# A decoder layer on eight cores: first query stack picked by matmuls, rows of maxima brought in by transfers

## The chip, the cores and the metric

One Trainium2 chip, all eight NeuronCores. Each core computes the whole layer for one element of the batch of 8, and nothing is exchanged between cores. The metric is the device time in microseconds of the slowest core; the median of three runs before the change is 164.41 us (164.2 to 164.41). TensorE is called PE here, VectorE DVE, ScalarE ACT, GpSimd POOL, and SyncE SP.

## The reference, cut to what matters

The layer has three parts, each with a residual and a layer norm: linear attention on x, softmax cross attention of x on a context, and a gated feed-forward with low-rank experts. The change lies in the second part, 16 heads of 16 features, 512 queries by 512 keys:

```python
q = _split_heads(query @ Wq.T + bq)
k = _split_heads(key @ Wk.T + bk)
v = _split_heads(value @ Wv.T + bv)
scores = jnp.einsum('bhqd,bhkd->bhqk', q, k) / np.sqrt(HEAD_DIM)
attn = jax.nn.softmax(scores, axis=-1)
out = jnp.einsum('bhqk,bhkd->bhqd', attn, v)
```

It also touches the low-rank weights of the feed-forward (`ffn_B`), whose split and placing are moved.

## The kernel before, in words

**Stacks.** Queries and keys are held as sums of three bf16 parts (high, middle, low). For each head, six products of parts are stacked over the contraction: `QS` and `KS` have 6 x 16 = 96 rows (`ROWS`) per head, so one bf16 matmul gives scores of near fp32 precision. The parts lie with 128 features on the partitions, and the stacks need 16 features of a head on 16 partitions, so the stacks are written by transfers from SBUF to SBUF, issued by SP: `stack_K` (L347, six transfers of 256 KB) and `stack_Q` (L353, six of 128 KB for each half c of the heads). They stand in one queue, the keys first.

**Maxima.** The softmax needs each query's row maximum. There are 64 score tiles of 128 queries x 512 keys (16 heads, four tiles each). PE computes a tile into one of two PSUM banks (`max_scores`, L1085; the first six, `EARLY`, are computed another way, L1077, by fp32 matmuls of the query projection against a masked key projection `kmask`, so that they don't need the stacks), and DVE reduces it (`row_max`, L767). After each eight tiles (half a group of four heads, k = 0 to 7) DVE splits the negated maxima into three bf16 parts in four small operations (`split_max`, L780 to L789), PE turns them into rows with eight transposes (`max_rows`, L1095), and ACT copies them (`rows_copy`, L516, in the last case DVE, L833) into three further rows of `QS` on partitions 96 to 98. Against rows of ones in `KS` they subtract the maximum within the scores matmul.

**Scores and values.** 32 pairs p: `scores(p)` (L1112) computes keys x queries for two heads and 128 keys, ACT takes the exponential (L591), and six pairs later `values` (L1124) multiplies with V, in fp32, half of the queries in each pair. Pairs 4k to 4k+3 need the rows of half k.

**Order.** PE's order is written out by hand: `MAX_LEAD` = 12 tiles, then in each pair the scores, a tile, the values, a tile (three tiles in each of the first four pairs). The rows of half k are transposed after tile 8(k+1)+5 (+1 for halves 0, 1), which is the end of pair 4k-2: one pair lies between them and the first scores that need them. The rows of half 7 come at the end of pair 25. One PSUM bank (`MB`) serves the row transposes, the transposed outputs and columns. The second half of the query projection runs in pairs 0 and 1 (L976).

**Around it.** SP's queue holds, in this order: input loads, `stack_K`, `stack_Q` of half 0, of half 1, three small loads, the two 1 MB feed-forward weights, and the output. POOL splits the low-rank weights (L461 to L464), issues their six transfers (L466), then splits five of eight weight pieces.

Of the kernel before, what the change touches and what calls it, by code (L numbers as in the profile page):

```python
# [13 lines left out]
P = 128  # L14
# [7 lines left out]
H = 16  # L22
DH = 16
# [18 lines left out]
MB = 7  # L42

# [4 lines left out]
EARLY = 6  # L48
MAX_LEAD = 12
MAX_STEP = (3, 3, 3, 3) + (2,) * 28  # L50
# [4 lines left out]
for _p in range(NG * GH * 2):  # L55
    _first = MAX_TILES[-1][2] if MAX_TILES else MAX_LEAD
    MAX_TILES.append((_first, _first + (2 if _p < 4 else 1), _first + MAX_STEP[_p]))

VALUES_LAG = 6
OUT_AFTER = (15, 26, 31, None)  # L60
PROBS = 6
# [7 lines left out]
def decoder_layer(nc, d):  # L69
# [11 lines left out]
    TILES = NG * GH * NT  # L81
    KV = D + C * (P + 1)
# [15 lines left out]
    with ExitStack() as ctx:  # L98
# [14 lines left out]
        headmask = sb("headmask", [P, HL])  # L113
        headbias = sb("headbias", [P, HL])
# [11 lines left out]
        loraB = sb("loraB", [ER, F])  # L126
        loraB_part = [sb(f"loraB_part{i}", [ER, F], BF16) for i in range(NSPLIT)]
# [19 lines left out]
        nm_part = sb("nm_part", [P, 2, NT, NSPLIT, GH], BF16)  # L147
# [6 lines left out]
        with ExitStack() as early:  # L154
# [20 lines left out]
            kmask = kexp[:, :, :].rearrange("p j n -> p (j n)").rearrange("p (h t) -> p h t", t=T)  # L175
            kv = sb_early("kv", [P, NT, KV])
            ctxbd = sb_early("ctxbd", [P, C, P + HL])
            zden = sb_early("zden", [P, NT, C, HL])
            kf = sb_early("kf", [P, C, T])
# [47 lines left out]
        QS_in = [sem(f"QS_in{c}") for c in range(C)]  # L227
        w_o2_in = sem("w_o2_in")
# [3 lines left out]
        w_i_in = sem("w_i_in")  # L232
        w_out_in = sem("w_out_in")
# [4 lines left out]
        mask_ready, bias_ready = sem("mask_ready"), sem("bias_ready")  # L238
# [27 lines left out]
        kmask_ready, q2_ready = sem("kmask_ready"), sem("q2_ready")  # L266
        nm_step, nm_split = sem("nm_step"), sem("nm_split")
        rows_done, rows_ready = sem("rows_done"), sem("rows_ready")
# [20 lines left out]
        EARLY_HEADS = -(-EARLY // NT)  # L289

        X2T_BANK = (OB, MX[1])

        LAST_BANK = (MB, SC[1] + 1)

# [3 lines left out]
        def place(p):  # L298
# [7 lines left out]
        HT = GH // 2 * NT  # L306
        AT_ONCE = (0, 1, HALVES - 1)
# [4 lines left out]
        SETUP_IDENT, SETUP_MASK, SETUP_V, SETUP_K, SETUP_ALL = 4, 7, 8, 9, 14  # L312


        PIECES = [(raw[:, i:i + 512], part[0][:, i:i + 512], part[1][:, i:i + 512], arrived)
                  for raw, part, arrived in ((w_i, w_i_part, w_i_in), (w_out, w_out_part, w_out_in))
# [8 lines left out]
        def _(sp):  # L325
# [14 lines left out]
            load(w_q2[:, :, :], by_chunk("xattn_WqT"), w_q2_in)  # L340


            def stack_K(part, signal):
                sp.wait_ge(signal, C)
                for t in range(NTERM):
                    if K_PART[t] == part:
                        sp.dma_start(KS[t * DH:(t + 1) * DH, :, :], k_part[part][:, :, :]).then_inc(KS_in, 16)  # L347

            def stack_Q(c, part, signal, count):
                sp.wait_ge(signal, count)  # L350
                for t in range(NTERM):
                    if Q_PART[t] == part:
                        sp.dma_start(QS[t * DH:(t + 1) * DH, c:H:C, :], q_part[part][:, c, :]).then_inc(QS_in[c], 16)  # L353
# [6 lines left out]
            stack_Q(0, 2, qlo_ready, 1)  # L360
            stack_Q(1, 0, qhi_ready, 2)
# [20 lines left out]
        def _(pool):  # L382
# [7 lines left out]
            for m in (ident, identb):  # L390
# [8 lines left out]
                                         pattern=[[DH, HL], [0, DH]], channel_multiplier=-1))  # L399
            step(nc.gpsimd.memset(V[:, :, :, DH:2 * DH], 1.0))  # L400
# [20 lines left out]

            def split_K_low(c):
# [26 lines left out]
            pool.wait_ge(q2_ready, C)  # L449
# [8 lines left out]
            pool.wait_ge(loraB_in, 16)  # L458
            n0 = n_setup[0]
            assert n0 == SETUP_ALL, n0  # L460
            step(nc.gpsimd.tensor_copy(loraB_part[0][:, :], loraB[:, :]))  # L461
            step(nc.gpsimd.tensor_tensor(loraB[:, :], loraB[:, :], loraB_part[0][:, :], ALU.subtract))
            step(nc.gpsimd.tensor_copy(loraB_part[1][:, :], loraB[:, :]))
            step(nc.gpsimd.tensor_tensor(loraB_part[2][:, :], loraB[:, :], loraB_part[1][:, :], ALU.subtract))  # L464
            for t, w in enumerate(K_PART):
                pool.dma_start(lora_k[t * DH:(t + 1) * DH, :], loraB_part[w][:, :]).then_inc(lora_in, 16)  # L466

            for i, (raw, high, low, arrived) in enumerate(PIECES[:POOL_PIECES]):
                pool.wait_ge(arrived, 16)
# [25 lines left out]
        def _(act):  # L495
# [55 lines left out]

            act.wait_ge(bias_ready, 1)
            for j in range(EARLY_HEADS):
                nc.scalar.activation(kmask[:, j, :], ps[:, 0, :], ACT.Identity, bias=headbias[:, j:j + 1],
                                     scale=headmask[:, j:j + 1]).then_inc(kmask_ready, 1)
# [4 lines left out]
            def Q_high(c, bank):  # L560
                act.wait_ge(Q_done, c + 1)
                nc.scalar.activation(q2[:, c, :], ps[:, bank, :], ACT.Identity, bias=b_q2[:, c:c + 1])\
                    .then_inc(q2_ready, 1)
# [15 lines left out]
            def att2T_copy(c):  # L579
                act.wait_ge(a2T_done, c + 1)  # L580
                copy(att2T[:, c, :], ps[:, MB, :]).then_inc(a2T_ready, 1)

            Q_high(0, 0)
            rows_copy(0)
            for p in range(PAIRS):
# [61 lines left out]
        def _(dve):  # L647
# [34 lines left out]
            def q_sum(c):  # L682
# [694 lines left out]
```

## Time and profile before

| | |
|---|---|
| median of the runs | 164.41 us |
| span of the profiled execution, slowest core (core 1) | 165.2 us |
| spans of the eight cores | 160.5 to 165.2 us |
| PE busy | 143.6 us (87%) |
| DVE busy | 110.3 us (67%) |
| ACT busy | 72.1 us (44%) |
| POOL busy | 62.4 us (38%) |

The page has no other time for the profiled execution than its span. The granted clock of PE in 40 slices of 4.13 us, and the share of the DMA engines, are in the page as

```
PEclk 9999999999995699999779999999999999999997
DMA  5996000899980004979400000000000000000003
```

A digit is a tenth; 9 is full. The two dents of the clock lie at 50 to 57 us and at 78 to 86 us.

### The profile page before, as it was taken

The numbers are of one execution on the slowest core, as the hardware profiler recorded it, in microseconds if no ns is written. First come the engines' busy times: TensorE is split into PE (matmuls) and PEld (weight loads), VectorE is DVE, ScalarE is ACT, GpSimd is POOL, SyncE is SP. The second block draws the span as 40 slices with busy tenths as digits, with TensorE's granted clock in tenths as the row PEclk, the third lists the DMA queues.
The fourth block names the chain that finished last, engine by engine and source line by source line (L and its number), as shares of the span: only waits on it lengthen the run. The fifth ranks groups of instructions, "written<-read, shape, count | busy, mean of one in ns | idle before, by whom it ended". The sixth has DMA issues, their size and how long they took to land.

```text
span 165.2 us, 2363 instructions; the slowest of 8 cores (160.5 to 165.2 us)
## 1 busy us (share of the span) xinstructions
PE 143.6 (87%) x869; PEld 74.0 (45%) x869; DVE 110.3 (67%) x253; ACT 72.1 (44%) x100; POOL 62.4 (38%) x73
## 2 busy tenths in 40 slices
PE   6599899999907998997798999999997998999910
PEld 2134566863302433331323333333573995689910
DVE  2064757854826489979788979538457184999891
ACT  3017406533000269774466687976313503655011
POOL 6974300740170007039999300000004600499432
PEclk9999999999995699999779999999999999999997
DMA  5996000899980004979400000000000000000003
GB/s 120 197 309 218 0 0 4 124 121 116 117 95 0 0 0 88 123 138 326 146 18 6 0 0 4 0 0 0 4 2 0 4 0 0 0 0 4 0 0 127
DMA packets 7417, 9.96 MB, mean 60 GB/s; under 512 B 1085, under 2 KB 5181, under 8 KB 7406
## 3 DMA queue, kind: packets, MB, share of 16 engines
q1 hardware_dynamic: 6510, 8.76, 27.7%
q10 hardware_dynamic: 704, 0.86, 2.1%
q0 software_dynamic: 192, 0.20, 0.5%
q8 instruction: 7, 0.11, 0.3%
q14 instruction: 4, 0.03, 0.1%
HBM read 5.94 MB, written 0.52 MB: 39 GB/s over the span
## 4 chain that ended last, share of the span: by engine, by line
PE 63%; DVE 18%; DMA 8%; ACT 3%; SPq 2%; POOL 2%; issue 2%; POOLq 0%; ACTq 0%; DVEq 0%
PE ps L1124 10%; PE ps L1085 8%; PE ps L1112 7%; PE ps L1231 7%; PE ps L1253 6%; DVE nm L767 5%; DMA w_dq<-in_attn_Wdq 4%; DMA QS<-q_part 4%; PE ps L976 3%; PE ps L991 3%; PE ps L970 3%; PE ps L1095 3%; DVE stats L655 3%; SPq L353 2%; PE ps L1149 1%
## 5 line engine op out<-in xcount | busy, mean ns | idle before, releaser
L767 DVE TENSOR_REDUCE nm<-ps 128x1 f32<-128x512 f32 x64 | 42.9, 687 | 13.7 <-PE ps L1085 12.5
L591 ACT ACTIVATE prob<-ps 128x1024 f32<-128x1024 f32 x32 | 32.7, 1024 | 13.3 <-PE ps L1112 12.6
L1085 PE MATMUL ps<-KS,QS 96*128 96x512 bf16 x58 | 23.6, 417 | 6.8 <-DMA QS<-q_part 4.4
L1124 PE MATMUL ps<-prob,V 128*32 128x256 f32 x256 | 20.1, 402 | 0.3 <-DVE O L849 0.3
L1112 PE MATMUL ps<-QS,KS 99*128 99x512 bf16 x64 | 19.7, 389 | 0.0
L411 POOL TENSOR_TENSOR rstd<-vareps,half 128x2 f32<-128x2 f32 x6 | 4.5, 751 | 39.6 <-DVE vareps L661 39.6
L1085 PEld LDWEIGHTS ps<-KS,QS 96*128 96x128 bf16 x58 | 5.7, 100 | 24.8 <-DVE nm L767 14.7
L487 POOL TENSOR_TENSOR hid_part<-prob,hid_part 128x512 fp32r<-128x512 f32 x7 | 11.9, 1736 | 11.5 <-ACT hid_part L516 11.5
L516 ACT ACTIVATE QS<-ps 3x1024 bf16<-3x1024 bf16 x7 | 7.1, 1017 | 20.2 <-PE ps L1095 20.2
L991 PE MATMUL ps<-warm 128*128 128x512 bf16 x41 | 13.7, 460 | 1.3 <-DVE warm L648 1.3
L1253 PE MATMUL ps<-w_out_part,hid_part 128*128 128x256 f32 x96 | 12.5, 289 | 0.0
L1231 PE MATMUL ps<-x2T_part,w_i_part 128*128 128x256 f32 (+1 forms) x72 | 12.5, 327 | 0.0
L1253 PEld LDWEIGHTS ps<-w_out_part,hid_part 128*128 128x128 f32 x96 | 12.0, 189 | 0.3
L1124 PEld LDWEIGHTS ps<-prob,V 128*32 128x32 f32 x256 | 5.6, 109 | 12.3 <-issue 8.1
L1231 PEld LDWEIGHTS ps<-x2T_part,w_i_part 128*128 128x128 f32 x72 | 10.2, 190 | 1.2 <-issue 0.2
L944 DVE TENSOR_TENSOR prob<-prob,O 128x512 f32<-128x512 f32 x8 | 7.8, 974 | 0.3
L1112 PEld LDWEIGHTS ps<-QS,KS 99*128 99x128 bf16 x64 | 5.5, 99 | 5.0 <-issue 1.9
L512 ACT ACTIVATE x<-x,shift,rstd 128x256 f32<-128x256 f32 x4 | 2.4, 600 | 12.0 <-POOL shift L415 12.0
L991 PEld LDWEIGHTS ps<-warm 128*128 128x128 bf16 x41 | 4.4, 112 | 6.8 <-issue 3.5
L401 POOL MEMSET KS<- 3x8192 bf16 x1 | 6.9, 6919 | 0.1
L693 DVE TENSOR_SCALAR headbias<-headmask,cols 128x8 f32<-128x8 f32 x1 | 2.5, 2485 | 6.2 <-DMA cols<-in_cols 6.2
L1095 PE MATMUL ps<-identb,nm_part 128*3 128x128 bf16 x64 | 5.3, 230 | 1.5 <-DVE nm_part L789 1.3
(181 smaller groups left out, 227.3 us busy)
## 6 DMA issues: line engine op xcount, KB each, us to landing
KS<-k_part SPq DMA_DIRECT2D x6, 256.0 KB, 8.3
QS<-q_part SPq DMA_DIRECT2D x12, 128.0 KB, 5.4
w_i<-in_ffn_WiT SPq DMA_DIRECT2D x1, 1024.0 KB, 5.9
w_out<-in_ffn_WoT SPq DMA_DIRECT2D x1, 1024.0 KB, 8.9
xT<-in_xT SPq DMA_DIRECT2D x2, 256.0 KB, 5.3
ctxT<-in_ctxT ACTq DMA_DIRECT2D x1, 512.0 KB, 11.6
x<-in_x SPq DMA_DIRECT2D x1, 512.0 KB, 11.1
out<-x SPq DMA_DIRECT2D x2, 256.0 KB, 2.1
```

The source lines that it names most:

```text
L487: nc.gpsimd.tensor_tensor(hid_part[1][:, f % HID, :], hid[:, f, :], hid_part[0][:, f % HID, :].bitcast(F32), ALU.subtract).then_inc(hid_lo, 1)
L516: return nc.scalar.activation(dst, src, ACT.Copy)
L591: nc.scalar.activation(prob[:, u % PROBS, 2 * i:2 * i + 2, :], ps[:, SC[p % 2]:SC[p % 2] + 2, :], ACT.Exp, scale=SCALE).then_inc(exp_done, 1)
L767: nc.vector.reduce_max(nm[:, g % 2, t, j:j + 1], ps[:, MX[n % 2], :], AX_X, negate=True)\
L944: nc.vector.tensor_tensor(hid[:, f, :], hid[:, f, :], t2[:, f % 2, :], ALU.add).then_inc(h_ready, 1)
L991: nc.tensor.matmul(ps[:, bank, :], warm[:, 0:P], warm[:, :], start=True, stop=True)
L1085: nc.tensor.matmul(ps[:, MX[n % 2], :], QS[0:ROWS, slot(g, j), chunk(t)], KS[0:ROWS, slot(g, j), :], start=True, stop=True).then_inc(mx_do ...
L1095: last = nc.tensor.transpose(ps[ROWS:MROWS, MB, :].bitcast(BF16)[:, a * T + t * P:a * T + (t + 1) * P], nm_part[:, g % 2, t, :, 2 * i + a] ...
L1112: last = nc.tensor.matmul(ps[:, SC[p % 2] + a, :], KS[0:MROWS, head, chunk(kt)], QS[0:MROWS, head, :], start=True, stop=True)
L1124: last = nc.tensor.matmul(ps[32 * j:32 * j + 32, OB, queries], V[:, kt, GH * g + j, :], prob[:, u % PROBS, j, queries], start=(kt == 0 and ...
L1231: nc.tensor.matmul(ps[:, f % Z, ts], w_i_part[w][:, c * F + f * P:c * F + (f + 1) * P], x2T_part[a][:, c, ts], start=(n == 0 and c == 0 an ...
L1253: last = nc.tensor.matmul(ps[:, Z + j // 2, (j % 2) * D:(j % 2 + 1) * D], hid_part[a][:, f % HID, chunk(j)], w_out_part[w][:, f * D:(f + 1 ...
```

## The change

- `by_feature` lays the features out as (group half a, feature d, head j of 4): one group of four heads lies on 64 partitions. The transfers of `stack_K` and `stack_Q` are each cut into two by a: 12 for the keys, 12 for half 1 of the queries, and 6 for half 0, since group 0 (a = 0, c = 0) is no longer stacked by transfers.
- Group 0's four query stacks are made by PE: nine matmuls for heads 0 to 2 and three for head 3, with 0/1 matrices `pick` built by POOL at the start, and a copy by ACT per head. The six early tiles with `kmask`, `headmask` and `headbias` are gone; all 64 tiles use the stacks, so tile 0 waits for `KS`.
- The rows of half k: `nm_part` is laid out so that one transpose gives 24 rows of 128 elements, ACT copies them to `nm_rows` in SBUF, and SP moves them into `QS` by two transfers (`set_rows`). `scores` waits for these. The transposes keep their place in PE's order (half 1 moves from tile 17 to tile 21).
- POOL instead of DVE splits the maxima of halves 1 to 6. The low-rank weights' load, split (now 128 x 128) and transfers move: load to the first loads, split early on POOL, transfers to SP between `stack_Q` of half 1 and `set_rows(1)`. The feed-forward weights are loaded in four pieces between the `set_rows`.
- `MX` and `MB` become a ring of three banks. 14 tiles lead; three per pair in pairs 0 and 1 only. `values` is done whole in every second pair. The second half of the query projection comes after tiles 1 and 3. Fewer warming matmuls stand in the lead.

```diff
-EARLY = 6
-MAX_LEAD = 12
-MAX_STEP = (3, 3, 3, 3) + (2,) * 28
+MAX_LEAD = 14
+MAX_STEP = (3,) * 2 + (2,) * 30
...
-        AT_ONCE = (0, 1, HALVES - 1)
+        AT_ONCE = (0, HALVES - 1)
...
                 for t in range(NTERM):
-                    if K_PART[t] == part:
-                        sp.dma_start(KS[t * DH:(t + 1) * DH, :, :], k_part[part][:, :, :]).then_inc(KS_in, 16)
+                    for a in range(2):
+                        if K_PART[t] == part:
+                            sp.dma_start(KS[t * DH:(t + 1) * DH, a * HL:(a + 1) * HL, :],
+                                         k_part[part][a * P // 2:(a + 1) * P // 2, :, :]).then_inc(KS_in, 16)
+
+            def set_rows(k):
+                sp.wait_ge(rows_ready, k + 1)
+                first = slot(k // 2, k % 2 * 2)
+                for a in range(2):
+                    sp.dma_start(QS[ROWS:MROWS, first + C * a, :], nm_rows[a * NSPLIT * NT:(a + 1) * NSPLIT * NT, k % 2, :])\
+                        .then_inc(rows_set[k % 2], 16)
...
             stack_Q(0, 2, qlo_ready, 1)
+            set_rows(0)
             stack_Q(1, 0, qhi_ready, 2)
             stack_Q(1, 1, qmid_pool, 1)
             stack_Q(1, 2, qlo_pool, 1)
...
+            sp.wait_ge(setup_pool, SETUP_LORA)
+            for t, w in enumerate(K_PART):
+                sp.dma_start(lora_k[t * DH:(t + 1) * DH, :], loraB_part[w][:, :]).then_inc(lora_in, 16)
+
+            set_rows(1)
+            sp.wait_ge(QS_in[1], 16 * 2 * NTERM)
...
+            for i, (dst, src) in enumerate(pieces):
+                load(dst, src, w_in[i])
+                set_rows(2 + i)
+            set_rows(6)
+            set_rows(7)
...
+            def pick_copy(j):
+                act.wait_ge(picked, j + 1)
+                copy(QS[0:ROWS, slot(0, j), :], ps[0:ROWS, PICK_BANK[j], :]).then_inc(pick_ready, 1)
...
             def rows_copy(k):
                 act.wait_ge(rows_done, k + 1)
-                first = slot(k // 2, k % 2 * 2)
-                copy(QS[ROWS:MROWS, first:first + C + 1:C, :],
-                     ps[ROWS:MROWS, MB, :].bitcast(BF16).rearrange("p (j t) -> p j t", t=T)).then_inc(rows_ready, 1)
+                if k >= 2:
+                    act.wait_ge(rows_set[k % 2], 32 * (k // 2))
+                copy(nm_rows[:, k % 2, :], ps[0:NSPLIT * HT, RING_BANK["rows", k], 0:P // 2].bitcast(BF16))\
+                    .then_inc(rows_ready, 1)
...
+            def pick_part(j, part):
+
+                ins = nc.tensor.matmul(ps[0:ROWS, PICK_BANK[j], :], pick[part][:, j, :], q_part[part][:, 0, :],
+                                       start=(part == 0), stop=(part == NSPLIT - 1))
...
             def scores(p):
                 g, i, kt = place(p)
-                pe.wait_ge(rows_ready, 2 * g + i + 1)
+                pe.wait_ge(rows_set[i], 32 * (g + 1))
...
-            maxima(0, EARLY + 2)
-            for n in range(EARLY + 2, MAX_LEAD):
-                maxima(n, n + 1)
-                keep_warm(SC[1], 2)
...
+            for n in range(MAX_LEAD):
+                if n:
+                    maxima(n, n + 1)
+                if n > GH:
+                    keep_warm(SC[1], 1)
+                if n in Q1_AFTER:
+                    project_half(OB, w_q2, x1T, chunk(1), Q1_AFTER.index(n), Q_done)
```

## Rows read from the trace of the kernel before

**Rows 1.** Chain of waits that ended last: start us, us, engine or transfer.

```profile
44.06 5.96 DMA QS<-q_part
50.16 0.60 PE ps L1085
118.73 0.63 PE ps L1149 x2
```

**Rows 2.** Timeline of PE, scores of pairs 0, 4, 8, 11, 13 and 24.

```profile
57.34 0.60 PE L1112 MATMUL ps<-QS,KS 99*128 99x512 bf16 x2
...
66.02 0.60 PE L1112 MATMUL ps<-QS,KS 99*128 99x512 bf16 x2
...
72.35 0.60 PE L1112 MATMUL ps<-QS,KS 99*128 99x512 bf16 x2
...
79.95 0.61 PE L1112 MATMUL ps<-QS,KS 99*128 99x512 bf16 x2
...
84.62 0.60 PE L1112 MATMUL ps<-QS,KS 99*128 99x512 bf16 x2
...
104.74 0.60 PE L1112 MATMUL ps<-QS,KS 99*128 99x512 bf16 x2
```

**Rows 3.** Busy time of each engine by stretch, last: clock, DMA share, GB/s.

```profile
96.37:103.19 6.82, 6.82 (x59) 2.29 (x57) 5.62 (x13) 5.60 (x6) 0.00 (x0) 1.00 0.01 2
66.02:104.74 38.72, 36.15 (x274) 12.34 (x272) 33.13 (x63) 25.93 (x27) 18.58 (x20) 0.96 0.37 81
```

**Rows 4.** Timeline of PE, inside a pair and at the end of the pairs.

```profile
99.47 0.60 PE L1112 MATMUL ps<-QS,KS 99*128 99x512 bf16 x2
99.90 0.38 PE L1085 MATMUL ps<-KS,QS 96*128 96x512 bf16 x1
100.21 0.64 PE L1124 MATMUL ps<-prob,V 128*32 128x256 f32 x8
100.78 0.39 PE L1085 MATMUL ps<-KS,QS 96*128 96x512 bf16 x1
101.01 0.60 PE L1112 MATMUL ps<-QS,KS 99*128 99x512 bf16 x2
...
102.65 0.61 PE L1095 MATMUL ps<-identb,nm_part 128*3 128x128 bf16 x8
...
116.80 1.93 PE L1124 MATMUL ps<-prob,V 128*32 128x256 f32 x32
```

**Rows 5.** Timeline of DVE, around the small splits of the maxima.

```profile
58.19 2.64 DVE L767 TENSOR_REDUCE nm<-ps 128x1 f32<-128x512 f32 x4 [0.42 <-PE ps L1085]
...
77.59 1.68 DVE L789 TENSOR_TENSOR nm_part<-nm,nm_part 128x8 bf16<-128x8 f32 x1
```

**Rows 6.** Busy time by stretch, where PE idled and its clock fell.

```profile
46.00:50.00 4.00, 0.00 (x0) 0.00 (x0) 0.51 (x1) 0.00 (x0) 2.70 (x4) 1.00 0.67 78
50.00:51.00 1.00, 0.84 (x2) 0.14 (x2) 0.21 (x1) 0.00 (x0) 0.00 (x0) 0.57 0.00 0
55.00:57.00 2.00, 2.00 (x6) 0.76 (x5) 0.69 (x1) 0.42 (x1) 0.00 (x0) 0.51 0.00 0
...
78.00:79.00 1.00, 0.11 (x1) 0.00 (x0) 1.00 (x1) 0.00 (x0) 1.00 (x1) 1.00 1.01 339
...
81.00:82.00 1.00, 1.00 (x9) 0.13 (x2) 0.50 (x1) 0.98 (x2) 1.00 (x3) 0.50 0.26 66
```

**Rows 7.** Timelines of SP's queue and of POOL: issues and waits for transfers.

```profile
62.81 3.73 SPq L353 DMA_DIRECT2D QS<-q_part  x6
...
71.48 0.37 SPq L327 DMA_DIRECT2D w_i<-in_ffn_WiT  x1
...
14.46 3.60 POOL L405 TENSOR_TENSOR x<-x,rows 128x256 f32<-128x256 f32 x4 [3.14 <-DMA x<-in_x]
...
44.59 0.76 POOL L438 MEMSET stack<- 128x800 bf16 x1 [9.05 <-DMA KS<-k_part]
```

**Rows 8.** Transfer issues: line engine op xcount, KB each, median us to landing.

```profile
QS<-q_part SPq DMA_DIRECT2D x12, 128.0 KB, 5.4
out<-x SPq DMA_DIRECT2D x2, 256.0 KB, 2.1
lora_k<-loraB_part POOLq DMA_DIRECT2D x6, 32.0 KB, 1.9
```

**Rows 9.** Busy time by stretch after SP's issue at 62.81; last two: DMA share, GB/s.

```profile
63.20:63.60 0.40, 0.17 (x1) 0.00 (x0) 0.40 (x1) 0.40 (x1) 0.40 (x1) 1.00 0.00 0
63.60:64.00 0.40, 0.06 (x1) 0.06 (x1) 0.40 (x2) 0.38 (x2) 0.40 (x1) 1.00 0.03 10
64.00:64.20 0.20, 0.20 (x2) 0.14 (x3) 0.20 (x1) 0.20 (x1) 0.13 (x2) 1.00 0.66 159
```

More of the change, by code:

```diff
@@ L125, in decoder_layer @@
         bg_row = rows[:, 3 * D:].rearrange("p (j e) -> p j e", e=E)
[L126 to L127 removed]
+        loraB = sb("loraB", [P, ER * F // P])
+        loraB_part = [sb(f"loraB_part{i}", [P, ER * F // P], BF16) for i in range(NSPLIT)]
         lora_k = sb("lora_k", [P, F], BF16)
@@ L178, in decoder_layer @@
             zden = sb_early("zden", [P, NT, C, HL])
+            pick = [sb_early(f"pick{i}", [P, GH, ROWS], BF16) for i in range(NSPLIT)]
             kf = sb_early("kf", [P, C, T])
@@ L231, in decoder_layer @@
         lora_in = sem("lora_in")
-        w_i_in = sem("w_i_in")
-        w_out_in = sem("w_out_in")
+        w_in = [sem(f"w_in{i}") for i in range(4)]
         out_st = sem("out_st")
@@ L351, in stack_Q @@
                 for t in range(NTERM):
-                    if Q_PART[t] == part:
-                        sp.dma_start(QS[t * DH:(t + 1) * DH, c:H:C, :], q_part[part][:, c, :]).then_inc(QS_in[c], 16)
+                    for a in range(1 - c, 2):
+                        if Q_PART[t] == part:
+                            sp.dma_start(QS[t * DH:(t + 1) * DH, a * HL + c:(a + 1) * HL:C, :],
+                                         q_part[part][a * P // 2:(a + 1) * P // 2, c, :]).then_inc(QS_in[c], 16)
             stack_K(0, khi_ready)
@@ L399, in _ @@
                                          pattern=[[DH, HL], [0, DH]], channel_multiplier=-1))
+            for i in range(NSPLIT):
+                step(nc.gpsimd.memset(pick[i][:, :, :], 0.0))
+            by_head = ident[:, 0:P // 2].rearrange("p (d j) -> p j d", j=GH)
+            for t, part in enumerate(Q_PART):
+                step(nc.gpsimd.tensor_copy(pick[part][:, :, t * DH:(t + 1) * DH], by_head))
             step(nc.gpsimd.memset(V[:, :, :, DH:2 * DH], 1.0))
@@ L550, in _ @@
             K_mid(1)
[L552 to L555, printed above, removed]
             for h in range(2):
@@ L577, in out_copy @@
                 copy(O[:, g % 2, :], ps[:, OB, :]).then_inc(o_copied, 1)
-            def att2T_copy(c):
-                act.wait_ge(a2T_done, c + 1)
-                copy(att2T[:, c, :], ps[:, MB, :]).then_inc(a2T_ready, 1)
             Q_high(0, 0)
+            for j in range(GH):
+                pick_copy(j)
+            Q_high(1, OB)
+            nc.scalar.activation(q2[:, 1, :], ps[:, OB, :], ACT.Identity, bias=b_q2[:, 1:2]).then_inc(q2_ready, 1)
             rows_copy(0)
@@ L774, in split_max @@
                 whole = nm[:, g % 2, :, js]
-                high, middle, low = (nm_part[:, g % 2, :, a, js] for a in range(NSPLIT))
+                high, middle, low = (nm_part[:, k % 2, :, a, :].rearrange("p a t -> p t a") for a in range(NSPLIT))
                 if step == 0:
-                    if g >= 2:
-                        dve.wait_ge(rows_done, k - 3)
+                    if k >= 2:
+                        dve.wait_ge(rows_done, k - 1)
                     dve.wait_ge(mx_free, HT * (k + 1))
@@ L798, in maxima @@
                             split_max(done, step)
-                    elif done >= 0 and done not in AT_ONCE and 1 <= since <= 4:
-                        split_max(done, since - 1)
             dve.wait_ge(qhi_ready, 1)
@@ L1090, in max_rows @@
                 g, i = k // 2, k % 2
-                take_MB(rows_ready, k + 1)
-                pe.wait_ge(nm_split, k + 1)
-                for a in range(2):
-                    for t in range(NT):
-                        last = nc.tensor.transpose(ps[ROWS:MROWS, MB, :].bitcast(BF16)[:, a * T + t * P:a * T + (t + 1) * P],
-                                                   nm_part[:, g % 2, t, :, 2 * i + a], identb[:, :])
+                bank = take("rows", k, rows_ready, k + 1)
+                pe.wait_ge(*split_of(k))
+                last = nc.tensor.transpose(ps[0:NSPLIT * HT, bank, 0:P // 2].bitcast(BF16),
+                                           nm_part[:, k % 2, :, :, :].rearrange("p a s t -> p (a s t)"), identb[:, :])
                 last.then_inc(rows_done, 1)
@@ L1114, in scores, with values @@
                 last.then_inc(sc_done, 1)
-            def values(u, halves=(0, 1)):
+            def values(u):
                 g, kt = u // KT, u % KT
@@ L1189, in _ @@
                 if 0 <= v < 2 * (UNITS - KT):
-                    values(v // 2, (v % 2,))
+                    if v % 2 == 0:
+                        values(v // 2)
                 elif v >= 0:
```

226 lines of the change are left out of this document (129 added, 97 removed).

## The prediction

> **What bounds the kernel now.** I read the chain of waits first, then PE's timeline through the cross attention, then busy time by stretches, then the queues. Up to 40 us the chain is input loads and the first attention, which the change leaves alone but for work off the path. At 44 us it is a transfer: the first stacked tile (tile 6) starts at 50.16 when the query stack has landed [rows 1]. PE stood still in 46 to 50 and then ran at the lower of its two clock levels (1.2 GHz, 0.5) until 57 [rows 6]. From the first scores at 57.34 to the last values at 118.73 the chain is nearly all PE: four undisturbed pairs take 6.82 us, all of it PE busy, DVE 5.62, ACT 5.60 [rows 3]. There are two disturbances: a small split on DVE took 1.68 us beside POOL's long operations [rows 5], PE idled in 78 to 79, and the clock fell again [rows 6]. So a gain must shorten PE's work or the start, and what delays PE's start of a pair is paid in full.
>
> I set my steps against four marks of PE: scores of pair 0 at 57.34, of pair 4 at 66.02, of pair 8 at 72.35, of pair 24 at 104.74 [rows 2]; then the end of the values at 118.73 [rows 1].
>
> **Work that I cost at nothing.** POOL's nine set-up operations for `pick` are some 3 us, estimated from the small operations of the trace; POOL waited 3.14 us for x at 14.46 [rows 7], and after it stood idle until the keys' low part near 29, so without that cover an overrun of several us is still free. `headmask` and `kmask` go from DVE and ACT where both wait for something else: no gain. The low-rank split becomes 128 elements wide instead of 1024 and lies before POOL's next need at 29 us. The key transfers are twice as many with the same bytes; the DMA engines, not the issues, bound them, and the last landed before POOL's operation at 44.59 [rows 7]. I keep 44.6 for the new tile 0 (bounds 44 to 46).
>
> **Start, to the rows of half 0.** The high query part comes some 0.7 us sooner, as ACT's fp32 copy ahead of it goes; the nine picks and three copies end near 43.9, before the keys: free. DVE takes 0.66 us per tile [rows 5]. At the full clock PE does tile 0 (44.6), three picks, tile 1, half a projection (a fp32 matmul pair of about 0.9), tiles 2 and 3 and so on: DVE starts at 45.2, loses about 0.6 at the projection, and has eight tiles at 51.1. The split 0.8, transpose 0.1 to 0.2 and short copy 0.3 (a guess between nothing and the 1.02 of the present wide one) give the rows ready at R = 52.4. At half clock the picks are 1.3, each projection half 1.8, and R is about 55.0. Here PE works in single short pieces from 39 to 42 and then stands still 2.3 us; the rows show the low level after 4 us of standing still [rows 6]. I take R = 54.5, bounds 52.4 and 56.
>
> **From the rows ready to the scores.** This is new: two transfers instead of none. A transfer of 32 KB landed 1.9 us after its issue, one of 256 KB on SP's queue 2.1 [rows 8]. For the second of the two small ones I add one issue: six issues took 3.73, or 0.62 each [rows 7]. So the rows are there 0.05 + 0.62 + 1.9 = 2.6 us after they are ready, and, with transpose and copy, L = 3.1 us after PE reaches the transpose (bounds 2.6 and 3.7: on SP's queue data only starts to move about 1.2 us after the issue at 62.81 [rows 9], which leaves little room below).
>
> A rule bears on this. The trace's 1.9 us is of POOL's queue [rows 8]. By the Trainium skill, page "DMA: Bandwidth & Descriptors", section "Latency and other measured facts", a transfer issued by SP moves its first byte after about 0.6 us and one issued by POOL after about 1 us; an estimate by that page puts L at 2.7 and the time about 2 us lower than my sum. The 1.2 us of [rows 9] speaks against it, so I stay with the rows.
>
> **SP's queue before the rows of half 1.** `set_rows(0)` waits on SP for R, and all behind it waits too: 12 transfers of query half 1, then six of the low-rank weights, then `set_rows(1)`. That is 2 + 12 + 6 = 20 issues at 0.62, 12.4 us, then one more issue and 1.9 of landing: the rows of half 1 land at R + 14.9. Nearest rows for one issue: 0.37 (a load) and 0.62 (a stack) [rows 7]; at 0.37 it is R + 9.7. With 0.62 and R = 54.5 the scores of pair 4 start at 69.4, **3.4 us later** than before. Without this queue DVE's tiles would have allowed about 65. PE runs dry at about R + 8, so it stands still near 7 us: longer than the 4 us that made the clock fall, and it stayed low for some 7 us there [rows 6]. Pairs 4 to 6 are 4.5 us of PE at full clock (next part); with pairs 4 and 5 and their warming matmuls at half clock (2.6 each) and most of pair 6, I take 7.3 to the transpose of half 2 at 76.7. Bounds 5 and 8.5.
>
> **The steady pairs.** PE per pair is now scores 0.44, tile 0.31, values 0.57, tile 0.23 [rows 4]. The values done whole are about 0.95 in every second pair (eight halves in a row took 1.93, or 0.48 per half [rows 4]), instead of 2 x 0.57. The one transpose saves about 0.45 of the 0.61 [rows 4] in each four pairs. PE work for four pairs falls from 6.82 to about 5.7, DVE's to 8 x 0.66 = 5.3. That would be a gain of 1.1 x 5. But the rows of half k are transposed at the end of pair 4k-2, and pair 4k needs them; between them stands pair 4k-1, which has no values now: 0.9 us of PE against L = 3.1. So PE waits 2.1 us in each four pairs. The cycle is scores of 4k to the transpose at the end of 4k+2 (two pairs with values, one without: 2 x 1.85 + 0.9 = 4.55) plus L = 7.65 us, against 6.82. Before, ACT's copy of 1.02 fitted into pair 4k-1 with its 1.54 [rows 4].
>
> So scores of pair 8 at 76.7 + 3.1 = 79.8; four cycles of 7.65 lead to pair 24 at 110.4, **5.7 later**. (Before, the same stretch held the two disturbances, some 4.5 us over five times 6.82; this is what POOL's taking over the splits gives back, and it is in the marks.)
>
> **The end.** Half 7 has two pairs and one set of output transposes between transpose and need: 1.9 + 0.9 to 1.05, about L: no wait. The whole values and the earlier copy of the outputs save about 0.3. The new wait for the outputs of group 2 before the first projection is met about 1 us earlier than PE arrives. The feed-forward is the same; its weights come by 100 us in either case. **Sum: 5.7 - 0.3 = +5.4 us** on the span of 165.2, so 170.6; the profiled execution is 0.8 above the median of the runs, and on 164.41 it is 169.8.
>
> **Rivals.**
>
> 1. *The clock falls in every cycle.* PE now stands still 2.1 us of each 7.65. In the rows of before the pause in 78 to 79, with smaller ones around it, was enough for 0.50 in 81 to 82 [rows 6], and pairs 11 and 12 (79.95 to 84.62 [rows 2]) took 4.67 instead of twice 1.54 [rows 4]. If the four cycles after pair 8 each lose 1.6, the sum is +11.8; if half of them, +8.6. Middle: 174.5. Against it: whole values make the rest dense, and shorter pauses near 60 to 64 did nothing. The Trainium skill, "TensorE: Matmul & The Clock Gate", section "HAM oscillation — how this bites in real kernels", tells of a loop that waits for a transfer in each turn and so starts each turn at the half clock; that is this rival, and what it would do here is the sum above.
> 2. *Cheap issues.* If a half-size or tiny transfer issues in 0.37, half 1's rows land at R + 9.7 = 64.2, no longer the bound; pair 4 starts at about 65, 1 sooner, and the pause is some 3 us. The transpose comes 6 later, pair 8 at 74.1 (+1.8), pair 24 at 104.7 (0), the end -0.3: about 164.1.
> 3. *The other side: the start wins.* The clock stays full from 44.6 on, R = 52.4; issues cost 0.5 (R + 12.4 = 64.8 for pair 4, 1.2 sooner), and L is 2.7. Then pair 8 is at 64.8 + 6.0 + 2.7 = 73.5, four cycles of 7.25 give pair 24 at 102.5, 2.2 sooner, and 161.9 in all. It decides at pair 4's start: below about 66.5, with L below 2.9, the change is faster. For it: less PE work, and the DVE splits of 1.68 gone for good. Against it: the low clock after a pause in both places of [rows 6].
>
> **How the numbers follow.** Forecast (queue and latency as summed) 0.42; rival 1 0.22; rival 2 0.13; rival 3 0.23. Forecast's own range is 167 to 172. Below 0.2% either way (about what a measurement of this kernel can tell) I count as the same; it can come only from rival 2, 0.03, which otherwise gives 0.05 to each side. Faster 0.28, same 0.03, slower 0.69. Range 162.0 to 175.0: it cuts the upper half of rival 1 and some of rival 3.
>
> **What would show it.** In the timeline after: tile 0 near 44.6; SP's queue with issues packed from R to `set_rows(1)`, and the scores of pair 4 released by a transfer into `QS` at 67 to 71; in the waits, PE's scores waiting for transfers from `nm_rows` into `QS`, some 15 us in total, near 2 us in each four pairs, where before it had none; the clock low after the pause at pair 4; small splits on DVE only at halves 0 and 7; PE busy lower by 5 us or more. The prediction is wrong if the scores of pair 4 start before 66, or if the pairs run at under 6.8 per four, which would mean that the transfers land in under about 2.3 us from the transpose.

## The result and the profile after

The changed kernel takes 181.07 us (median of 5 runs) against 164.41 before; the ratio of the runs is 1.092, 95% interval 1.083 to 1.101. It is slower by 9%, against my 3.3% (169.8) and outside my range, which ended at 175.0. Some executions, whatever the kernel, fall into a slower state; the times here are medians of all runs, the ratios and intervals leave those executions out. The profiled execution took 181.07 with a span of 179.6 on its slowest core (core 2); spans of the eight cores are 172.7 to 179.6.

The page's row of the granted clock in 40 slices (now 4.49 us each) has low digits all through the cross attention (slices 10 to 28), where before there were two dents:

```profile
PEclk9999999998796995699879696978999999999997
```

PE's timeline, first scores of pairs 4, 8, 12, 16, 20 and 24, with the transposes (L1158) of halves 2 and 3, answering to [rows 2]; the bracket is the time PE stood idle ahead of the row and what ended it:

```profile
69.10 1.03 PE L1175 MATMUL ps<-QS,KS 99*128 99x512 bf16 x2 [6.08 <-DMA QS<-nm_rows]
...
76.45 0.23 PE L1158 MATMUL ps<-identb,nm_part 128*24 128x128 bf16 x1
...
79.60 0.60 PE L1175 MATMUL ps<-QS,KS 99*128 99x512 bf16 x2 [1.90 <-DMA QS<-nm_rows]
...
84.50 0.23 PE L1158 MATMUL ps<-identb,nm_part 128*24 128x128 bf16 x1
...
88.05 0.89 PE L1175 MATMUL ps<-QS,KS 99*128 99x512 bf16 x2 [2.31 <-DMA QS<-nm_rows]
...
98.28 0.88 PE L1175 MATMUL ps<-QS,KS 99*128 99x512 bf16 x2 [1.46 <-DMA QS<-nm_rows]
...
107.91 0.61 PE L1175 MATMUL ps<-QS,KS 99*128 99x512 bf16 x2 [1.90 <-DMA QS<-nm_rows]
...
118.10 0.60 PE L1175 MATMUL ps<-QS,KS 99*128 99x512 bf16 x2 [1.88 <-DMA QS<-nm_rows]
```

Every fourth pair waits for the transfers of the rows. Pair 4 starts 3.1 us later than before (66.02), pair 8 7.3 later (72.35), pair 24 13.4 later (104.74); the values end at 132.9 instead of 118.7, 14.2 later, and the spans differ by 14.4. So nearly all of the loss is made between pairs 0 and 24, and the last 0.8 behind pair 24. The two profiles show different cores. This one issued its first key transfer at 26.20, the core shown before at 28.38, because its input loads were in sooner; with equal loads the marks would lie up to 2.2 us later still. SP's queue, start and duration of all issues of a line, answering to [rows 7]:

```profile
53.28 1.59 SPq L384 DMA_DIRECT2D QS<-nm_rows  x2
54.92 7.62 SPq L392 DMA_DIRECT2D QS<-q_part  x12
62.59 3.80 SPq L408 DMA_DIRECT2D lora_k<-loraB_part  x6
66.43 1.54 SPq L384 DMA_DIRECT2D QS<-nm_rows  x2
68.01 0.42 SPq L353 DMA_DIRECT2D w_i<-in_ffn_WiT  x1
```

SP issues without a gap from 53.28, when the rows of half 0 are ready, to 67.97; the rows of half 1 come last. For the later halves nothing is queued ahead; the chain of waits shows one such passage:

```profile
84.77 0.28 ACT nm_rows L589
85.06 0.72 SPq L384
85.78 0.04 issue
85.82 2.18 DMA QS<-nm_rows
88.01 0.05 issue
88.05 0.89 PE ps L1175 x2
```

The copy is short (0.28, it was 1.02), but the issue of the first transfer (0.72) and the whole of the second (2.18 from the start of its issue to its landing) stand where nothing stood. Busy time by stretch (length, PE, its weight loads, DVE, ACT, POOL, then clock, DMA share, GB/s), answering to [rows 3] and [rows 6]:

```profile
62.64:69.00 6.36, 0.38 (x2) 0.03 (x1) 1.11 (x2) 0.56 (x1) 0.88 (x4) 0.90 0.20 50
69.00:74.00 5.00, 4.90 (x12) 1.79 (x13) 2.08 (x3) 2.05 (x2) 0.00 (x0) 0.50 0.32 108
...
79.60:88.05 8.45, 6.15 (x33) 1.71 (x33) 5.21 (x8) 4.26 (x5) 3.00 (x9) 1.00 0.20 68
88.05:98.28 10.23, 8.25 (x38) 2.36 (x38) 5.80 (x10) 4.74 (x6) 4.17 (x7) 0.83 0.14 47
98.28:107.91 9.63, 7.73 (x34) 1.88 (x34) 5.22 (x8) 4.25 (x5) 2.68 (x7) 0.82 0.18 57
107.91:118.10 10.19, 7.86 (x34) 1.94 (x34) 5.86 (x12) 4.74 (x6) 2.12 (x4) 0.83 0.00 1
```

Four pairs took 8.45 us where the clock held, and 9.6 to 10.2 in the three stretches where it fell once more (0.82 or 0.83 on average, 0.5 soon after the wait). Without waits and at full clock it had been 6.82.

This is the slowest core, and the slowest core sets the time. On the other seven the waits are alike (1.5 to 2.5 us ahead of pairs 8 to 24), but the clock did not fall equally often in the four cycles from pair 8 to 24: in three of them on cores 0 and 4 as here, in only one on cores 1, 3, 5, 6 and 7. Core 5, pairs 8 to 12 and 12 to 16:

```profile
76.05:84.22 8.17, 6.15 (x33) 1.71 (x34) 5.21 (x8) 4.27 (x5) 2.76 (x7) 1.00 0.20 66
84.22:94.46 10.24, 8.25 (x38) 2.36 (x38) 5.84 (x10) 4.74 (x6) 4.43 (x8) 0.83 0.16 51
```

### The profile page after: what moved, and what is told of

The parts are those of the page before. It is cut to its first block, busy times and chain, and to the rows that moved or that the text cites. A ratio compares the mean times of both kernels' runs of the same rounds, so it can differ in the third digit from the quotient of the medians.

```text
span 179.6 us, 2062 instructions; the slowest of 8 cores (172.7 to 179.6 us)
## 1 busy us (share of the span) xinstructions
PE 144.6 (81%) x694; PEld 69.5 (39%) x694; DVE 101.1 (56%) x227; ACT 66.5 (37%) x101; POOL 62.5 (35%) x100
## 4 chain that ended last, share of the span: by engine, by line
PE 52%; DMA 14%; SPq 13%; DVE 10%; ACT 4%; issue 2%; POOL 1%; ACTq 0%; POOLq 0%; DVEq 0%
PE ps L1185 11%; PE ps L1175 7%; PE ps L1302 6%; DMA QS<-nm_rows 6%; PE ps L1324 6%; PE ps L1150 5%; DMA KS<-k_part 5%; PE ps L1034 4%; SPq L377 4%; SPq L392 4%; DMA w_dq<-in_attn_Wdq 3%; SPq L384 3%; SPq L408 2%; DVE stats L724 2%; DVE nm L829 1%
## 5 line engine op out<-in xcount | busy, mean ns | idle before, releaser
L829 DVE TENSOR_REDUCE nm<-ps 128x1 f32<-128x512 f32 x64 | 41.5, 687 | 33.8 <-PE ps L1150 33.6
L1175 PE MATMUL ps<-QS,KS 99*128 99x512 bf16 x64 | 22.5, 442 | 15.5 <-DMA QS<-nm_rows 15.5
L1150 PE MATMUL ps<-KS,QS 96*128 96x512 bf16 x64 | 26.2, 441 | 2.4 <-DMA KS<-k_part 2.4
L1185 PE MATMUL ps<-prob,V 128*32 128x512 f32 x128 | 20.1, 709 | 1.5 <-ACT O L589 1.0
L1150 PEld LDWEIGHTS ps<-KS,QS 96*128 96x128 bf16 x64 | 7.0, 109 | 26.1 <-DVE nm L829 12.4
L1049 PE MATMUL ps<-warm 128*128 128x512 bf16 x44 | 15.8, 459 | 1.2 <-DVE warm L717 1.2
L529 POOL CAST nm_part<-nm 128x8 bf16<-128x8 f32 x6 | 1.3, 218 | 41.8 <-DVE nm L829 41.8
L1302 PEld LDWEIGHTS ps<-x2T_part,w_i_part 128*128 128x128 f32 x72 | 10.2, 190 | 1.2 <-issue 0.2
L753 DVE SCALAR_TENSOR_TENSOR qT<-qexp,qT 128x512 f32<-128x512 f32 x2 | 1.5, 727 | 11.8 <-ACT qexp L594 11.8
L585 ACT ACTIVATE x<-x,shift,rstd 128x256 f32<-128x256 f32 x4 | 2.4, 600 | 13.4 <-POOL shift L469 13.4
L1185 PEld LDWEIGHTS ps<-prob,V 128*32 128x32 f32 x128 | 2.8, 113 | 9.6 <-issue 6.2
L589 ACT ACTIVATE hid_part<-prob 128x512 fp32r<-128x512 f32 x7 | 4.4, 633 | 4.9 <-PE ps L1324 3.1
```

What stands on the lines that cost most here:

```text
L829: nc.vector.reduce_max(nm[:, g % 2, t, j:j + 1], ps[:, RING_BANK["max", n], :], AX_X, negate=True)\
L1049: nc.tensor.matmul(ps[:, bank, :], warm[:, 0:P], warm[:, :], start=True, stop=True)
L1150: nc.tensor.matmul(ps[:, bank, :], QS[0:ROWS, slot(g, j), chunk(t)], KS[0:ROWS, slot(g, j), :], start=True, stop=True).then_inc(mx_done, 1)
L1175: last = nc.tensor.matmul(ps[:, SC[p % 2] + a, :], KS[0:MROWS, head, chunk(kt)], QS[0:MROWS, head, :], start=True, stop=True)
L1185: last = nc.tensor.matmul(ps[32 * j:32 * j + 32, OB, :], V[:, kt, GH * g + j, :], prob[:, u % PROBS, j, :], start=(kt == 0), stop=(kt == K ...
L1302: nc.tensor.matmul(ps[:, f % Z, ts], w_i_part[w][:, c * F + f * P:c * F + (f + 1) * P], x2T_part[a][:, c, ts], start=(n == 0 and c == 0 an ...
```

## The experiments

My theory after the result: the two transfers are the whole loss, by three effects that can be told apart: SP's order ahead of the rows of half 1, the three microseconds in each four pairs, and the clock that falls in the waits. The main rival: other parts of the change cost too (values in bursts, POOL's slower splits, fewer warming matmuls). Each kernel was timed against the kernel before on the same chip; ratios are against that, with their 95% intervals. The kernel before took 164.4 us beside the changed kernel and 165.7 to 166.6 on the chips of the experiments, so ratios compare better than times.

**e1: the low-rank transfers behind the rows of half 1.**

```diff
-            sp.wait_ge(setup_pool, SETUP_LORA)
-            for t, w in enumerate(K_PART):
-                sp.dma_start(lora_k...)
             set_rows(1)
+            sp.wait_ge(setup_pool, SETUP_LORA)
+            for t, w in enumerate(K_PART):
+                sp.dma_start(lora_k...)
```

> The changed kernel, with the six transfers of the low-rank weights issued behind the two of the rows of half 1 instead of ahead of them. Queue theory: SP ends the query stack's issues at 62.6, so the rows' issues start at 62.7 instead of 66.4 and the scores of pair 4 at 65.3 instead of 69.1; the time falls by 3.8 us, or up to 5.5 if the shorter pause (2.4 instead of 6 us) spares some of the low clock: 175.5 to 177.5. Rival: DVE's tiles or POOL's split bound pair 4, and the order on SP is indifferent: within 1 us of 181.

Measured: 176.02 us, ratio 1.059 (1.053 to 1.065), from 1.092. Pair 4 stood idle 2.58 us instead of 6.08:

```profile
66.06 0.60 PE L1175 MATMUL ps<-QS,KS 99*128 99x512 bf16 x2 [2.58 <-DMA QS<-nm_rows]
```

SP's order ahead of half 1 costs about as much as its six issues, 3.8 us, and some clock: 0.033 of the ratio are 5.4 us. The queue theory holds, its rival falls.

**e2: the rows without transfers, all else of the change kept.**

```diff
-                last = nc.tensor.transpose(ps[0:NSPLIT * HT, bank, 0:P // 2].bitcast(BF16),
-                                           nm_part[:, k % 2, :, :, :].rearrange("p a s t -> p (a s t)"), identb[:, :])
+                for a in range(2):
+                    for t in range(NT):
+                        last = nc.tensor.transpose(ps[ROWS:MROWS, bank, :].bitcast(BF16)[:, a * T + t * P:a * T + (t + 1) * P],
+                                                   nm_part[:, k % 2, a, :, t], identb[:, :])
...
-                pe.wait_ge(rows_set[i], 32 * (g + 1))
+                pe.wait_ge(rows_ready, 2 * g + i + 1)
```

> The changed kernel with the rows of the maxima made as before: eight transposes into partitions 96 to 98 of PSUM and one copy into the query stack, no transfers; all else of the change stays (picks, ring of three banks, whole values, splits on POOL, pieces of weights). Theory that the two transfers (their 3 us, SP's queue ahead of them, and the clock that falls in the pauses) are the whole loss: pair 4 starts near 62, four pairs take 6.0 to 6.3 us, pair 24 starts at 93 to 96 instead of 118, and the time is 155 to 159, below the kernel before. Rival that the rest also costs (values in bursts, fewer warming matmuls, POOL's slower splits): 163 or more.

Measured: 160.37 us, ratio 0.963 (0.957 to 0.968). Taking back the transfers alone turns 9% slower into 4% faster, so they are the whole loss and more. With them go SP's waits for the rows, so the stack's and the weights' transfers are issued sooner too; e1, e3 and e4 tell the parts apart. The size was a little off: not 155 to 159. PE's timeline at pairs 4, 8 and 24, and busy time from 8 to 24:

```profile
63.51 0.59 PE L1174 MATMUL ps<-QS,KS 99*128 99x512 bf16 x2
...
69.89 0.60 PE L1174 MATMUL ps<-QS,KS 99*128 99x512 bf16 x2
...
98.12 0.61 PE L1174 MATMUL ps<-QS,KS 99*128 99x512 bf16 x2
```

```profile
69.89:98.12 28.23, 26.58 (x165) 8.68 (x165) 21.06 (x35) 20.70 (x23) 12.54 (x26) 1.00 0.10 33
```

The clock is full, pair 4 starts at 63.51 without a wait, but four pairs take 7.06 us, not 6.0 to 6.3: PE is idle 1.65 of the 28.23 and busy with 6.6 per four pairs. Of the idle time 1.1 us are two waits for ACT's output copy (0.52 and 0.58); the rest, 0.13 or 0.14 ahead of each fourth pair, is ACT's copy of the rows (1.03), which outlasts the pair without values.

**e3: the transposes earlier, transfers and SP's order kept.**

```diff
-        ROWS_AFTER_TILE = {HT * (k + 1) + (1 if k in AT_ONCE else 5): k for k in range(HALVES - 1)}
+        ROWS_AFTER_TILE = {HT * (k + 1) + (1 if k in AT_ONCE else 2): k for k in range(HALVES - 1)}
```

> The changed kernel with the rows of halves 1 to 6 transposed after tile 8(k+1)+2 instead of +5, one and a half pairs sooner; transfers and SP's order as they are. If only the place of the 3 us decides: pair 4 stays at 69 (SP's queue), then two pairs (2.75 us) lie over the transfers, the pauses of 2 us shrink to 0.3, the clock stays up, and four pairs take 6.3 instead of 9.6: 165 to 169. Rival that the transfers themselves are slow or delayed by other traffic: over 175.

Measured: 167.16 us, ratio 1.001 (0.997 to 1.005). One number in a table takes the whole 9% away. PE's timeline at pairs 4, 8, 12 and 24:

```profile
68.35 1.03 PE L1175 MATMUL ps<-QS,KS 99*128 99x512 bf16 x2 [5.26 <-DMA QS<-nm_rows]
...
76.60 0.59 PE L1175 MATMUL ps<-QS,KS 99*128 99x512 bf16 x2
...
82.99 0.60 PE L1175 MATMUL ps<-QS,KS 99*128 99x512 bf16 x2 [0.25 <-DMA QS<-nm_rows]
...
102.89 0.59 PE L1175 MATMUL ps<-QS,KS 99*128 99x512 bf16 x2
```

Pair 4 is still late by SP's order; from pair 8 to 24 four pairs take 6.57 us, with waits of 0.3. Two pairs over a transfer hide it, one does not.

**e4: warming matmuls in the waits, the waits kept.**

```diff
             for p in range(PAIRS):
+                if p in (4, 8, 12, 16, 20, 24):
+                    pe.wait_ge(exp_done, p - 1)
+                    keep_warm(SC[0], 30 if p == 4 else 9)
                 scores(p)
```

> The changed kernel with warming matmuls in PE's pauses ahead of pairs 4 (30) and 8, 12, 16, 20, 24 (9 each), at the end of which the rows are still awaited. They compute nothing that is used. Clock theory: the waits stay (pair 4 near 69), but pairs run at the full clock: four pairs take 7.6 to 7.9 instead of 9.6, pairs 4 to 7 lose 2 us less; 170 to 174. Rival that the clock adds little and the waits are all: 179 or more.

Measured: 175.24 us, ratio 1.045 (1.037 to 1.053). PE's timeline at pair 12, then busy time over pairs 8 to 12 and later:

```profile
85.12 2.11 PE L1049 MATMUL ps<-warm 128*128 128x512 bf16 x9
87.52 0.61 PE L1175 MATMUL ps<-QS,KS 99*128 99x512 bf16 x2 [0.29 <-DMA QS<-nm_rows]
```

```profile
80.00:90.00 10.00, 9.71 (x54) 2.92 (x54) 6.20 (x10) 5.07 (x6) 4.54 (x9) 1.00 0.25 86
90.00:100.00 10.00, 9.48 (x52) 3.43 (x50) 6.85 (x13) 5.60 (x7) 3.99 (x8) 1.00 0.17 55
```

The scores still come no sooner behind their transpose (3.16 us at pair 8, 3.5 at pair 12; ahead of pairs 8, 16, 20 and 24 the warming fills the wait whole), and the clock stays at 1.00. Pairs 4 to 24 take 41.9 us (71.30 to 113.20) instead of 49.0 (69.10 to 118.10): the low clock costs 7.1 us there, 2.7 of it in pairs 4 to 7. The time is 1 us above what I expected: the four cycles took 8.5 each, not 7.6 to 7.9.

**e5: e2 with the values by halves.** In each pair `values(v // 2, (v % 2,))` instead of all of it in every second one.

> e2_no_hop with the values done by halves again, one half in each pair, as before the change. In e2 four pairs took 7.06 us on average, where my sum for PE alone was about 6.2 with eight transposes. If the whole values gain the 0.17 per unit that their longer matmuls save, halves cost 2 us: 162 to 163. If bursts cost as much as they save (DVE starved in the pair without values, PE waiting 0.5 for the output copy twice): within 0.5 of 160.4.

Measured: 158.96 us, ratio 0.957 (0.952 to 0.963); run again beside e9 as e5b:

> The kernel of e5_no_hop_halves once more, on the same chip as e9, to compare the two paths of the rows: 158.5 to 159.5, above e9 by 0.5 to 2 if three pairs ahead cover the transfers, below it if the transfers still delay.

158.99 us, 0.960 (0.956 to 0.965). My expectation for a gain by whole values (162 to 163) falls; halves are no slower. Busy time from pair 8 to 24 shows PE without a gap, and with 1.1 us more work than in e2, in 0.5 us less time:

```profile
69.02:96.71 27.69, 27.69 (x229) 9.61 (x228) 22.17 (x34) 21.43 (x23) 12.58 (x26) 1.00 0.12 40
```

**e6 and e8: e3 with set_rows(1) moved forward, whole and by halves.**

```diff
             stack_Q(1, 0, qhi_ready, 2)
+            set_rows(1)
             stack_Q(1, 1, qmid_pool, 1)
             stack_Q(1, 2, qlo_pool, 1)
...
-            set_rows(1)
             sp.wait_ge(QS_in[1], 16 * 2 * NTERM)
```

> e3_rows_earlier with SP's order changed: set_rows(1) right behind the high parts of query half 1, the remaining six stack transfers and the low-rank ones behind it. All transfers of the change stay. If place and order are all that was wrong: pair 4 near 63.5 instead of 68.4, no long pause and no low clock there, pair 24 near 97: 5 to 6.5 us below e3, 160 to 162, about e2 or 1 less. Rival that the first scores of group 2 then wait for their stacks, or other traffic delays the rows: 163 or more.

> e6_order with the values by halves. Same question as e5 for the one-transpose path: PE's work is 6.2 to 6.3 per four pairs either way if halves cost 0.17 per unit; 1 to 2 us above e6 if the long matmuls are a gain, equal if bursts eat it.

Measured: e6 166.53 us, 1.006 (1.003 to 1.010); e8 164.55 us, 0.993 (0.990 to 0.997). My expectation for e6 (160 to 162) missed. In e6, SP's queue and PE at pair 8:

```profile
60.99 3.80 SPq L392 DMA_DIRECT2D QS<-q_part  x6
64.84 5.18 SPq L409 DMA_DIRECT2D lora_k<-loraB_part  x6
70.06 0.59 SPq L353 DMA_DIRECT2D w_i<-in_ffn_WiT  x1
70.70 1.55 SPq L384 DMA_DIRECT2D QS<-nm_rows  x2
```

```profile
74.37 1.03 PE L1175 MATMUL ps<-QS,KS 99*128 99x512 bf16 x2 [6.01 <-DMA QS<-nm_rows]
```

Pair 4 starts at 62.28 without a wait, but the same queue now stands ahead of the rows of half 2, copied at 65.1 and issued at 70.7. The wait was moved, not removed. e8 against e6 gives halves 1.3% over whole values, intervals apart, so whole values do cost something here; that it is their bursts is argued and not shown.

**e7: the rows issued by ACT on its own queue, from e3.** `act.dma_start(...)` behind ACT's copy, SP only loads.

> e3_rows_earlier with the two transfers of halves 0 to 6 issued by ACT right behind its copy, on its own queue, and SP's queue free of them. Queue theory: as e6, pair 4 near 62 to 63, 159 to 162; each pair of issues takes ACT 1.4 us in four pairs of 6.5, of which exponentials and copy take 4.4, so it has room. Rival that ACT's issues delay exponentials and PE waits for them: 163 or more.

Measured: 171.32 us, 1.032 (1.027 to 1.038); missed. ACT's queue, busy time of two stretches, and pair 4:

```profile
61.73 1.50 ACTq L643 DMA_DIRECT2D QS<-nm_rows  x2
...
68.62 1.03 PE L1177 MATMUL ps<-QS,KS 99*128 99x512 bf16 x2 [4.13 <-DMA QS<-nm_rows]
```

```profile
64.00:66.00 2.00, 0.49 (x3) 0.00 (x0) 1.22 (x2) 1.22 (x2) 0.50 (x3) 1.00 0.88 257
66.00:68.00 2.00, 0.00 (x0) 0.00 (x0) 0.00 (x0) 0.00 (x0) 0.38 (x2) 0.74 0.94 343
```

The rows were issued by 63.2 and landed at 68.6: SP, no longer held back by its waits for rows, issued all 2 MB of weights in 61.7 to 64.0, and the DMA engines were at 0.88 to 0.94 until 68. So the weights in pieces between the rows did protect them. ACT's issues cost too: PE waited 2.04 and 2.10 us for the output copy at two places where it had waited 0.35 and 0.41 in e3.

**e9, e10, e11: the low-rank transfers last; then the rows of half 2 ahead of the weights.** e9 is e8 with the six low-rank transfers behind `set_rows(7)`; e10 the same with whole values; e11 is e9 with `set_rows(2)` ahead of SP's wait for the query stack and of the first weight piece.

> e8_order_halves with the six transfers of the low-rank weights behind all rows on SP's queue. In e6 and e8 the queue theory showed one place later than I had looked: the rows of half 2, ready at 65.4, were issued at 70.7 behind six stack and six low-rank transfers and a weight piece, and pair 8 stood 5 to 6 us. With only the stack transfers ahead (done near 65) pair 8 starts at 69 to 69.5 instead of 74.6, the low clock behind the pause goes too: 7 us below e8's 164.5, 156.5 to 158.5, and 0.5 to 2 below e5, since one transpose is shorter than eight. Rival that the transfers cost more than their place: 160 or more.

> The same with the values whole, the form of the change. By e6 against e8 (2.0 us) and e2 against e5 (1.4 us) whole values cost 1.4 to 2 us: 158 to 160.5. If the long pause hid what they gain: equal to e9 or below.

> e9_order_halves_lora_last with the rows of half 2 also ahead of the first weight piece and of SP's wait for the last query stack: in e9 they were ready at 65.7, SP waited for the stack until 67.0 and issued them at 67.5, and pair 8 stood 2.1 us on the slowest core, enough for the low clock there. If it is still a matter of what stands ahead in SP's queue, pair 8 starts near 69, its pause is below 0.7 us, the clock stays up on all cores, and the time is 156.5 to 158.5, at or 1 to 2 below e5's 159. Rival that the stack transfers still in flight delay the small ones: 159.5 or more.

Measured: e9 161.26 us, 0.965 (0.956 to 0.973), above what I expected; its runs scatter (158.73 to 161.97, one of 169.68), and the ratio rests on two of them. In the profiled execution (161.35) pair 8 still stood 2.14 us on the slowest core, behind the wait for the stack, and the clock fell to 0.50; on core 3, with a pause of 1.37, it did not, but on core 6 it stayed at 1.00 behind a pause of 2.42, so the length of this pause alone does not decide. Cores 1 and 6:

```profile
71.26 1.04 PE L1175 MATMUL ps<-QS,KS 99*128 99x512 bf16 x2 [2.14 <-DMA QS<-nm_rows]
```

```profile
71.02 0.60 PE L1175 MATMUL ps<-QS,KS 99*128 99x512 bf16 x2 [2.42 <-DMA QS<-nm_rows]
```

e5b, timed beside it and without the transfers, has 0.960, and the intervals overlap. e10 had a median of 162.02, without an interval; whether whole values cost there stays open. e11: 157.47 us, 0.952 (0.946 to 0.957), as expected. SP's queue in e11, and PE at pairs 8 and 24:

```profile
62.55 3.80 SPq L392 DMA_DIRECT2D QS<-q_part  x6
66.96 1.54 SPq L384 DMA_DIRECT2D QS<-nm_rows  x2
68.55 0.42 SPq L353 DMA_DIRECT2D w_i<-in_ffn_WiT  x1
```

```profile
70.00 0.60 PE L1175 MATMUL ps<-QS,KS 99*128 99x512 bf16 x2
...
95.31 0.60 PE L1175 MATMUL ps<-QS,KS 99*128 99x512 bf16 x2
```

No wait ahead of pairs 4 to 24; four pairs take 6.33 us, against 6.92 in e5 (27.69 / 4) and 6.82 in [rows 3]. e11 is 4.8% faster than the kernel before and the fastest here; its interval overlaps those of e5 and e5b (0.957 and 0.960, the same kernel), so whether hidden transfers beat the copy stays open, though the cycle is shorter. It keeps every idea of the change but the whole values: what it alters otherwise is one number for the transposes' place and SP's order.

## Why the prediction was right and wrong

- **SP's queue ahead of half 1: right, its time in part by luck.** R was 53.3 (54.5 said), the rows landed 15.8 us later (14.9 said), pair 4 started at 69.10 (69.4 said). The difference of 0.9 is mostly the issues: the four of `set_rows` took 0.72 to 0.83 each, not 0.62, and the 18 others 0.64 with the gaps between them. That R came 1.2 sooner cancels it, so pair 4 lies nearer to my figure than its terms do. e1 confirms the step by changing it.
- **Low clock behind that wait: right.** 0.50 in 69 to 74, 7.4 us to the transpose of half 2 (7.3 said), pair 8 at 79.60 (79.8 said).
- **The latency in the steady pairs: right in kind, too small.** The waits of 1.5 to 2.3 us came in each four pairs (2.1 said), 15.5 us in all on PE. Transpose to scores was 79.60 - 76.45 = 3.15 at half 2 and 88.05 - 84.50 = 3.55 at half 3 (3.1 said). The cycle at full clock was 8.45, where I had 7.65: L is 0.45 of that, and the three pairs ahead of the transpose the rest (4.90 for 4.55); three cycles at mixed clock averaged 10.0.
- **Failed: the choice that the clock falls once.** This step was rival 1 of my list, with 0.22. I gave the clock's fall in each cycle less weight than its absence, although the nearest row ([rows 6]) had shown a fall after a shorter pause, and added it to no term of the sum. From pair 8 to pair 24 the forecast had 30.6 us, the rival 37.0, the trace 38.5. e4 sized it: 7.1 us between pairs 4 and 24, of which the forecast held 2.8. From pair 8 to 24 e4 took 34.1 us at full clock: of the 7.9 us that the forecast missed there, 4.4 are the clock and 3.5 the cycle, which I had too short. On five of the eight cores the clock fell in only one cycle after pair 8 (35.2 to 35.5 us from pair 8 to 24), so the size on the slowest core is that of its own falls. The Trainium skill, page "TensorE: Matmul & The Clock Gate", section "HAM oscillation — how this bites in real kernels", tells of a loop that starts each turn at half clock because it waits for a transfer in each; by that, the trace agrees in three of four cycles after pair 8 on this core, and in one of four on five others.
- **Mis-sized: PE's work per four pairs.** I had it fall from 6.82 to 5.7 by whole values and one transpose. PE was busy 6.15 in the one cycle at full clock. e2 shows 6.6 with eight transposes, where my terms give about 6.2. A pair with values, which I took at 1.85, is 1.93 by my own rows (0.44 + 0.31 + 0.95 + 0.23) and took 1.98 in e2 (69.89 to 71.87). Whole values gave no gain: e5 against e2 is level or better, e8 better than e6. What they cost in waits is small: PE waited twice, 0.52 and 0.45 us, for ACT's output copy ahead of whole values. I had also said that PE would be busy 5 us less; it was busy 144.6 us against 143.6, as work at the low clock takes longer.
- **The landing on SP's queue: right.** From the start of the second issue to the landing it took 1.78 to 2.18 us (1.9 assumed from POOL's queue). The other estimate, by the first-byte times of the Trainium skill, page "DMA: Bandwidth & Descriptors", section "Latency and other measured facts", had L = 2.7 and 2 us less in all. It did not come out; the measured L of 3.15 to 3.55 decides.
- **Mis-sized: the step from span to time.** I took the profiled execution of before as 0.8 above the median, with nothing around its span. The changed kernel's had 1.5 us around its span. The kernel before had 1.7 to 1.8 around its span in all its executions beside the experiments. So its profiled execution took about 166.9 by this, 2.5 above its median, and that is the difference between +14.4 in spans and +16.7 in medians. For that execution itself it is an estimate.
- **The start: right that it gains little.** Tile 0 started at 42.69 (44.6 said), with this core's first key transfer issued 2.2 us sooner. From tile 0 to R it took 10.6 (9.9 said): the clock was at 0.50 in 44 to 46, and the split on DVE took 2.0 us (0.8 said), for which PE stood idle 2.36.
- **The end: a small miss.** From the scores of pair 24 to the end of the values I had 0.3 us less than before; it took 0.8 more. The clock was at 0.50 once more in 120 to 122, behind the wait of 1.88 ahead of pair 24.
- **The other side (rival 3)** needed pair 4 before 66.5 and L below 2.9; neither came. Its idea, a gain of the rest, was right: e2, all of the change but the transfers, is 4% faster, and e11, with the transfers hidden and the values by halves, 5%. Which part of the rest brings the gain was not tested.

## What to carry to other kernels

A copy replaced by a transfer is cheap only where work of at least its full length (here 3 to 3.5 us from transpose to use) lies between its start and its use; count that work after the change, since the same change had thinned it. On an in-order queue, each small urgent transfer waits for all that is programmed ahead, and moving it forward moves the wait to the next one (e6), while a queue of its own lets bulk loads run into it (e7): lay the queue out by ready times and deadlines for all of them. Where a wait on PE repeats, price its clock in the sum and not among the rivals.

## What the hardware showed that I had not expected

- The low clock followed short pauses: after waits of 2.31, 1.46 and 1.90 us it was at 0.5 soon after, while the wait of 1.90 ahead of 79.60 brought no fall, nor one of 2.42 on core 6 in e9. What decides stays open.
- The tiny transfers (3 KB from 12 partitions into 3) took 0.70 to 0.83 us each to issue, the 64 KB ones of the stacks and the 32 KB ones of the low-rank weights about 0.60.
- A tiny transfer issued while 2 MB of weights moved (e7) landed over 5 us behind its issue, against 1.8 to 2.2 in the changed kernel.
